# An adaLN block with an FFN: W2's fourth chunk handled last, modulation vectors on other engines, W1/W3 blocks in other slots

### What is the reference?

```python
B, S, D, H = 16, 512, 512, 2048            # float32
mod = silu(c) @ wmod                       # [16, 6*512]: sa, ca, ga, sb, cb, gb
ga, gb = (sign(v) * maximum(abs(v), 0.25) for v in (ga, gb))   # sign(0) taken as 1
h = layernorm(x) * (1 + ca) + sa
# attention: QKV = layernorm(h, gamma, beta) @ W_in + b_in; K, V rotated;
# A = 0.5 * sum over the sequence of cos_sim(K) * cos_sim(V) + 0.5; Y = (A * Q) @ W_out + b_out
x = x + ga * (Y + h)
h = layernorm(x) * (1 + cb) + sb
hidden = fwht(silu(h @ W1.T) * (h @ W3.T)) # Walsh-Hadamard over H = 2048, / sqrt(2048)
out = x + gb * (hidden @ W2.T)
```

### What does the change do?

W2's fourth chunk (m = 3) is transformed in slots 8 to 10 of the prologue, turned and copied in slot 13, mixed in slot 14 from another buffer, and its low half is made on VectorE at the start of iteration 0. The six modulation vectors are taken from PSUM by ScalarE, and the sign and the floor of the two gates are done by GpSimd. The bias of Q is made before slot 0 on TensorE and read in slot 3. Two blocks of W1/W3, not four, are split ahead, now into z1t's buffer; the others are split in slots 0 to 10 of iteration 0, two each in slots 0, 8, 9 and 10. The statistics of sample 1 come after the first `hidden`, and loads, bounds and scales move to earlier slots. Declarations of semaphores are left out of the diff.

```diff
-W13_SLOT = {4: 0, 5: 1, 6: 4, 7: 5, 8: 6, 9: 7, 10: 8, 11: 9, 12: 10, 13: 11, 14: 12, 15: 13}
+W13_SLOT = {2: 0, 3: 0, 4: 1, 5: 2, 6: 4, 7: 5, 8: 6, 9: 7, 10: 8, 11: 8, 12: 9, 13: 9, 14: 10, 15: 10}
 MODS = [1, 0, 2, 4, 3, 5]
...
 SPREADS = [(0, 1), (1, 2), (3, 3), (6, 2)]
-NORMS_13 = [(0, 0), (0, 1), (1, 0), (1, 1), (2, 0), (2, 1), (3, 0), (3, 1)]
+NORMS_13 = [(1, 0), (1, 1), (2, 0), (2, 1), (0, 0), (0, 1), (3, 0), (3, 1)]
...
         fw_buf = [room[0], room[1], w13_f32[:, 12288:14336], room[2]]
-        w2_cols = [room[2], room[0], room[0], room[0]]
+        w2_cols = [room[2], room[0], room[0], w2_raw[:, 3]]
         sq_buf = prod[:].rearrange("p t c k -> p t (c k)")
+        nat_first = z1t[:].rearrange("p h c s -> p (h c s)").rearrange("p (k h d) -> p k h d", k=4, h=2)
         nat_w13 = xb[:].rearrange("p t d -> p (t d)").bitcast(F16).rearrange("p (k h d) -> p k h d", k=4, h=2)
...
         bank = [ctx.enter_context(nc.psum_tensor(f"bank{k}", [P, 512], F32)) for k in range(2)]
-        spread_ps = [bank[1], bank[1], lin_ps, lin_ps]
+        spread_ps = [bank[1], bank[1], gate_ps, lin_ps]
...
-            return nat_w13[:, 2 * (j % 2) + w]
+            return (nat_first if j < BLOCKS_FIRST else nat_w13)[:, 2 * (j % 2) + w]
...
-            eng.wait_ge(w13_in[w][j % 2], 16 * (j // 2 + 1))
+            eng.wait_ge(w13_in[w][j % 4], 16 * (j // 4 + 1))
...
                 sp.dma_start_transpose(w13[:, j, w].rearrange("p h c k -> p (h c) k"),
-                                       w13_nat(j, w).rearrange("p h d -> p (h d)")).then_inc(w13_in[w][j % 2], 16)
+                                       w13_nat(j, w).rearrange("p h d -> p (h d)")).then_inc(w13_in[w][j % 4], 16)
...
             def store_mods(k, upto):
-                sp.wait_ge(mods_ready, upto)
+                sp.wait_ge(mod_read, upto)
+                if upto > 2:
+                    sp.wait_ge(gates_made, upto // 3)
                 for n in range(k, upto):
...
             sp.wait_ge(bias_made, 1)
-            sp.dma_start(cos2[:], cos_dram.rearrange("(t p) r -> p t r", p=P)).then_inc(tables_in, 16)
+            sp.dma_start(cos2[:], cos_dram.rearrange("(t p) r -> p t r", p=P)).then_inc(cos_in, 16)
+            sp.wait_ge(bias_made, 2)
+            sp.wait_ge(win_split, 1)
+            load_w13(sp, 1)
+            sp.wait_ge(win_split, 2)
+            load_w13(sp, 2)
             sp.wait_ge(mod_made, 6)
             load_w13(sp, 0)
-            sp.wait_ge(bias_made, 2)
-            load_w13(sp, 1)
             store_mods(3, 6)
-            sp.wait_ge(win_split, 2)
-            load_w13(sp, 2)
-            sp.wait_ge(mods_bound, 1)
+            sp.wait_ge(bounds, 3)
             sp.wait_ge(w2_turned, 3 * C)
...
             load_mods2(sp, 0)
+            turn_w13(sp, 0)
+            turn_w13(sp, 1)
             spill(0)
...
                 turn_h2(0, t)
-            turn_w13(sp, 0)
-            turn_w13(sp, 1)
             next_x(0)
...
             turn_w13(sp, 5)
+            for w in range(2):
+                w13_landed(sp, 2, w)
+                w13_landed(sp, 3, w)
             for t in range(T):
...
             load_mods2(sp, 1)
-            for j in range(6, 14):
+            for j in range(6, J):
                 turn_w13(sp, j)
             spill(1)
-            turn_w13(sp, 14)
-            turn_h2(1, 0)
-            turn_h2(1, 1)
-            turn_w13(sp, 15)
-            turn_h2(1, 2)
-            turn_h2(1, 3)
+            for t in range(T):
+                turn_h2(1, t)
             for w in range(2):
...
             def prep_bias_q():
-                pe.wait_ge(mod_read, 6)
+                pe.wait_ge(mod_read, 3)
                 for q in range(C):
...
                     pe.wait_ge(mod_read, k - 1)
+                if k == 4:
+                    pe.wait_ge(q_read, 1)
                 ps = (gate_ps, lin_ps)[k % 2]
...
-            def mix_w2(m):
+            def mix_w2(m, quarters=(0, 1, 2, 3)):
...
                 cols_of = lambda q: w2_cols[m][:, q * 512:(q + 1) * 512]
-                for q in range(4):
+                for q in quarters:
                     pe.wait_ge(w2_copied, C * (2 if m == 0 else m + 1))
...
             prep_mod(3)
+            prep_bias_q()
             mix_w2(1)
...
                 if j == 6:
+                    turn_bounds(2)
                     turn_w2(2)
                 if j == 7:
-                    prep_bias_q()
-                    mix_w2(2)
+                    spread_bounds(2)
+                    mix_w2(2, (0, 1))
                 if j == 8:
-                    turn_bounds(2)
+                    mix_w2(2, (2, 3))
+                if j == 12:
+                    turn_bounds(3)
+                if j == 13:
+                    spread_bounds(3)
                     turn_w2(3)
-                    spread_bounds(2)
-                if j == 9:
+                if j == 14:
                     mix_w2(3)
-                if j == 13:
-                    turn_bounds(3)
-                if j == 14:
-                    spread_bounds(3)
                 slot(j, None, 0)
...
             def prep_c():
-                dve.memset(ones_col[:], 1.0)
+                dve.memset(ones_col[:], 1.0).then_inc(ones_ready, 1)
                 dve.memset(ones_row[:], 1.0)
...
                 done(dve.tensor_copy(gb[:, 0:C * B], bank[1][:, 0:C * B]), c_copied)
-            def mod_value(m):
-                k = MODS.index(m)
-                dve.wait_ge(mod_made, k + 1)
-                ps = (gate_ps, lin_ps)[k % 2][0:B, :]
-                if k >= 3:
-                    dve.wait_ge(stored, 32 if k < 5 else 48)
-                row = mods[:, k % 3]
-                if m in (0, 3):
-                    done(dve.tensor_copy(row, ps), mod_read)
-                elif m in (1, 4):
-                    done(dve.tensor_scalar(row, ps, 1.0, None, ALU.add), mod_read)
-                else:
-                    dve.tensor_copy(row, ps)
-                    done(dve.tensor_scalar(mod_tmp, ps, 0.0, 2.0, ALU.is_ge, ALU.mult), mod_read)
-                    done(dve.scalar_tensor_tensor(row, row, -1.0, row, ALU.mult, ALU.max))
-                    done(dve.tensor_scalar(row, row, 0.25, None, ALU.max))
-                    done(dve.scalar_tensor_tensor(row, mod_tmp, -1.0, row, ALU.add, ALU.mult))
-                dve.sem_inc(mods_ready, 1)
...
                 done(dve.tensor_tensor(acol[:], qcol[:], qcol[:], ALU.mult))
-                done(dve.tensor_reduce(bound[:, 3:4], acol[:], AX.X, ALU.max), bounds)
+                done(dve.tensor_reduce(bound[:, 3:4], acol[:], AX.X, ALU.max))
...
             def mod_bounds():
+                dve.wait_ge(mod_read, 5)
                 for k, m in enumerate((4, 3)):
                     ins = dve.tensor_reduce(bound[0:B, 4 + k:5 + k], mods[:, MODS.index(m) % 3], AX.X, ALU.max, apply_absolute_value=True)
-                done(ins, mods_bound)
+                done(ins, bounds)
...
-            def w2_low(m):
-                for q in range(4):
+            def w2_low(m, quarters=(0, 1, 2, 3)):
+                for q in quarters:
                     dve.wait_ge(w2_hi, m * C + q + 1)
...
                 dve.tensor_tensor(prod[:, t, 0], kv_tmp[:, 0], kv_tmp[:, 1], ALU.add)
+                if isinstance(b, int) and b == 0 and t == 0:
+                    dve.wait_ge(cos_in, 16)
                 link(b, dve.tensor_tensor(kv_tmp[:, 0], kv_tmp[:, 0], kv_tmp[:, 1], ALU.subtract))
...
                     dve.tensor_copy(h2t[:].rearrange("p h c s -> p (h c s)"), h2n.rearrange("p h c s -> p (h c s)")).then_inc(h2_ready, 1)
-                if j == 15 and not (isinstance(b, int) and b == last):
+                if j == 15 and not (isinstance(b, int) and b in (0, last)):
                     x_stats(b, b + 1)
...
             transform_w2(0, 2)
-            mod_value(1)
             transform_w2(1, 0)
...
             transform_w2(1, 1)
-            mod_value(0)
             transform_w2(1, 2)
...
                     centre(0, 0)
-                if j == 7:
-                    prep_bias_q()
                 attend(j, 0)
...
                     w2_scale()
-                    mod_value(2)
                     win_low(0)
...
                     prep_bias()
-                    mod_value(4)
-                    dve.wait_ge(tables_in, 16 * TABLES)
+                    prep_bias_q()
+                    dve.wait_ge(tables_in, 32)
                 if j == 4:
                     w2_low(1)
+                    mod_bounds()
+                if j == 5:
+                    wout_low()
+                    top_bounds(2)
+                if j == 6:
+                    y_scales()
+                if j == 7:
+                    w2_low(2, (0, 1))
+                if j == 8:
                     transform_w2(3, 0)
-                    mod_value(3)
+                    w2_low(2, (2, 3))
+                    w13_bounds()
+                if j == 9:
                     transform_w2(3, 1)
```

(122 more changed lines are left out.)

### What did one profiled run look like?

One profiled execution on the slowest core, in us unless ns is written; L12 is line 12 of the kernel. 1 busy time (PEld: TensorE's weight loads), 2 busy tenths in 40 slices (PEclk: granted clock), 3 DMA queues, 4 the chain that ended last, 5 costly groups with the idle time before them and its releaser, 6 DMA issues.

```text
span 2862.3 us, 38058 instructions
## 1 busy us (share of the span) xinstructions
PE 2763.5 (97%) x12664; PEld 1259.9 (44%) x12664; DVE 1717.9 (60%) x4417; ACT 738.8 (26%) x1263; POOL 454.9 (16%) x516
## 2 busy tenths in 40 slices
PE   6758999999999999999999999999999999999999
PEld 2323444444444444444444444444444444444444
DVE  7767576574747557474755747475574747557411
ACT  5243322222222222222222222222222222212211
POOL 0001112121111212111121211112121111212111
PEclk9879999999999999999999999999999999999999
DMA  6424240110303011030302103030210303021110
GB/s 238 140 56 94 45 133 16 56 55 22 88 4 92 15 55 55 22 88 4 92 15 59 52 22 89 7 89 15 63 48 22 88 7 89 14 67 44 24 40 15
DMA packets 224666, 160.22 MB, mean 56 GB/s; under 512 B 175152, under 2 KB 176432, under 8 KB 221984
## 3 DMA queue, kind: packets, MB, share of 16 engines
q1 hardware_dynamic: 224544, 159.00, 19.7%
HBM read 83.27 MB, written 33.75 MB: 41 GB/s over the span
## 4 chain that ended last, share of the span: by engine, by line
PE 91%; DVE 4%; issue 1%; DMA 1%; ACT 1%; SPq 1%; POOL 0%; POOLq 0%; DVEq 0%; ACTq 0%
PE lin_ps L510 8%; PE lin_ps L511 8%; PE lin_ps L512 8%; PE gate_ps L510 7%; PE acc L535 7%; PE gate_ps L511 7%; PE gate_ps L512 7%; PE acc L536 7%; PE acc L537 7%; PE bank L510 7%; PE bank L511 7%; PE bank L512 7%; DMA xa<-in_L_attn_X 0%; PE bank L553 0%; DMA w<-in_L_attn_W_in 0%
## 5 line engine op out<-in xcount | busy, mean ns | idle before, releaser
L1407 POOL TENSOR_TENSOR hl<-hid,hl 128x512 f16<-128x512 f32 x256 | 309.9, 1211 | 1868.8 <-ACT hl L1247 1868.8
L1046 DVE SCALAR_TENSOR_TENSOR hid<-lin_ps,u,hid 128x512 f32<-128x512 f32 x256 | 192.0, 750 | 495.7 <-PE lin_ps L512 453.7
L510 PE MATMUL gate_ps<-h2t,w 128*128 128x512 f16 x1024 | 388.8, 380 | 7.7 <-DMA w<-xb 4.2
L510 PE MATMUL lin_ps<-h2t,w 128*128 128x512 f16 x1024 | 389.1, 380 | 6.8 <-DVE hid L1046 6.8
L511 PE MATMUL lin_ps<-h2t,w 128*128 128x512 f16 x1024 | 389.0, 380 | 0.0
L512 PE MATMUL lin_ps<-h2t,w 128*128 128x512 f16 x1024 | 388.9, 380 | 0.0
L511 PE MATMUL gate_ps<-h2t,w 128*128 128x512 f16 x1024 | 388.8, 380 | 0.0
L512 PE MATMUL gate_ps<-h2t,w 128*128 128x512 f16 x1024 | 388.7, 380 | 0.0
L535 PE MATMUL acc<-w2t,hl 128*128 128x512 f16 x1024 | 388.1, 379 | 0.5 <-DVE xb L1050 0.4
L536 PE MATMUL acc<-w2t,hl 128*128 128x512 f16 x1024 | 388.1, 379 | 0.0
L537 PE MATMUL acc<-w2t,hl 128*128 128x512 f16 x1024 | 388.1, 379 | 0.0
(11 more groups left out here) (244 smaller groups left out, 3530.0 us busy)
## 6 DMA issues: line engine op xcount, KB each, us to landing
xa<-in_L_attn_X SPq DMA_DIRECT2D x16, 1024.0 KB, 5.8
x_rows<-xa SPq DMA_DIRECT2D x64, 256.0 KB, 2.2
xb<-x_rows SPq DMA_DIRECT2D x16, 1024.0 KB, 5.9
block_out<-xb SPq DMA_DIRECT2D x64, 256.0 KB, 2.0
ca<-mod_rows SPq DMA_DIRECT2D x32, 256.0 KB, 4.7
sa<-mod_rows SPq DMA_DIRECT2D x32, 256.0 KB, 5.4
w<-in_L_ffn_W SPq DMA_DIRECT2D x8, 1024.0 KB, 7.6
w<-in_L_wmod SPq DMA_DIRECT2D x6, 1024.0 KB, 7.4
```

What stands on the lines that cost most here:

```text
L510: pe.matmul(ps, lh, rh, start=k == 0, stop=False)
L1046: dve.scalar_tensor_tensor(hid[:], lin_ps[:], u13[:, J + j:J + j + 1], hid[:], ALU.mult, ALU.mult).then_inc(hid_done, 1)
L1407: pool.tensor_tensor(hl[:, j % 2, 1], hid[:], hl[:, j % 2, 0], ALU.subtract).then_inc(lo_done, 1)
```

### How fast was the old version?

| | before |
|---|---|
| median of 3 runs | 2865.16 us (2864.37 to 2866.11) |
| the profiled execution: its own time | 2864.42 us |
| its span | 2862.3 us |
| TensorE matmul busy | 2763.5 us (97%) |
| VectorE busy | 1717.9 us (60%) |
| ScalarE busy | 738.8 us (26%) |
| GpSimd busy | 454.9 us (16%) |
| mean granted TensorE clock | 0.985 |
| chain that ended last | TensorE 91%, VectorE 4%, issue 1%, DMA 1%, ScalarE 1% |

### Faster or slower?

Faster: a run takes 0.82% less time than it did.

The kernel after took 2840.28 us, the median of 4 runs (2839.13 to 2842.16), against 2864.76 us for the kernel before (median of 4): 24.5 us less, a ratio of 0.9918 with a 95% interval of 0.9901 to 0.9935. The profiled execution took 2842.16 us, the longest of the four, with a span of 2840.4 us. The forecast was 2847 us with a range of 2834 to 2859 us.

A forecast was written before the change was run, and what follows sets the result against it. The prediction took the prologue ahead of iteration 0 to be bounded by VectorE's order of work. Its terms, 16 - 4 - 2 + 6.5 + 3 - 2, gave about 18 us earlier, 2847 us, range 2834 to 2859 us.

The forecast's parts named there:

- What bounds the place: From about 240 us TensorE hardly waits, so only how soon iteration 0 runs at TensorE's pace can move the time.
- Middle of the prologue: Slots 4 to 9: 16 us gained, less 4 us for the Q bias ahead of slot 0 and butterflies in slot 10.
- The vectors: Middle of the prologue: VectorE loses six modulation vectors, some fourteen operations of about 0.68 us, 9 us in all.
- The wait for the last V tile: Middle of the prologue: VectorE's 9.3 us wait, behind the Q bias and a mix, should go too.
- The fourth chunk on TensorE: Middle of the prologue: only the chunk's VectorE butterflies were counted, six operations of 1.22 us or 7 us, leaving slots 4 and 5.
- End of the prologue: Slot 13 loses 2.73 us of low halves; fourth chunk's turn and mix precede the first W1/W3 matmul: net loss 2 us.
- Iteration 0: Start of the main loop: 6.5 us from a vanished wait, plus 3 for a warm TensorE, less 2 for a new wait.
- The warm TensorE: Iteration 0: a TensorE already warm gives some 3 us.
- The waits for blocks of W1/W3: Iteration 0: blocks 2 and 3, split after the statistics, bring a transpose wait about 2 us more than before.
- The strongest way to a slower time: Prologue: ScalarE's norms or GpSimd's gates delay W1/W3 loads and slot 8 waits; 2872 us; chance of slower 0.05.
- the vanished 6.5 us wait: Iteration 0: TensorE's 6.51 us wait for `hid` behind the statistics goes.

### Why was the prediction right on the outcome and wrong on where the time came from?

The change made the kernel 24.5 us faster; 18 us were forecast, and the range held the time. The main cause is the handling of W2's last two chunks: the fourth chunk is transformed, turned and mixed late, and the third chunk's mix is cut in two. With that part alone undone the changed kernel took 2856.5 us, 16.2 us more. The last blocks of W1/W3, split two a slot and done by slot 10, are next: with them one a slot up to slot 13, and the DMA queue in its old order, it took 2848.18 us, 7.9 us more. The modulation vectors off VectorE are worth 2.7 us by the medians (2843.02 us with them back) and 0.8 us by the spans of the traces, and the later statistics nothing (2840.12 us with them ahead of the first `hidden`). That only two blocks are split ahead, and not four, costs time: with four ahead the changed kernel took 2837.0 us, 3.3 us less. By the medians these parts together make 23.5 us of the 24.5.

**What bounds the place.** The prediction said that from about 240 us on TensorE hardly waits, that the iterations do not change, and that only their start counts. For iteration 1 and later that held: matmul busy time is 2763.5 us before and 2762.6 us after, and at iteration 1's first W1/W3 matmul the lead is 20.9 us of the 21.9 us between the spans. But iteration 0 is no such iteration yet; see the points on it below.

**Middle of the prologue: 16 us less 4 forecast, 20 measured.** The copy of h2t into place, which opens iteration 0, came 20.1 us earlier. With the W2 part undone it fell back by 19.7 us. So it was that part nearly alone, where the prediction took its 16 us from the six modulation vectors (9 us), the fourth chunk's butterflies (7 us) and the 9.3 us wait for the last V tile. Three sizes were off:

- The vectors. Fourteen operations left VectorE, but ahead of the first V tile it then waited 4.1 us for TensorE, and that tile was read only 0.9 us earlier: some 2.7 us of 9 were had.
- The wait for the last V tile. It shrank from 9.3 to 5.0 us and did not vanish. The Q bias and half of the third chunk's mix no longer stand ahead of that tile, but the other half waits for ScalarE's copies, which stand behind norms whose load ScalarE waited 7.95 us for. The halving accounts for some 4.4 us of the 19.7, an estimate from the traces (9.3 us of mix ahead of the tile with the part undone, 4.9 without).
- The fourth chunk on TensorE, which is the term that was mis-sized. The prediction counted its VectorE work alone. Between the last K tile and the first output tile stood TensorE's turn (3.65 us) and mix (7.1 us), and both held up the Q tiles: 40.5 us with the chunk there, 28.3 us without it.

**End of the prologue: a net loss of 2 us forecast.** Four low halves (2.73 us) left slot 13, but the stretch from the first output tile to the copy took 31.1 us in both kernels: a butterfly step of the fourth chunk (2.4 us) and two low halves (1.4 us) now stand in it. The chunk's turn and mix came ahead of the first W1/W3 matmul. The mix started only 2.4 us before the copy, at half clock, after TensorE had been idle for 13.2 us shortly before (granted clock 0.53 from 180 to 200 us). It took 9.9 us, and the step from the copy to the first W1/W3 matmul grew from 1.3 to 7.5 us: 6.2 us lost (4.8 and 4.9 in the traces of two other kernels with the same prologue). The mechanism was named, its price was two to three times too small. The Trainium skill's page "TensorE: Matmul & The Clock Gate" (What's actually happening) has the array at 1.2 GHz when idle and at 2.4 GHz when kept busy; the trace agrees, with pairs of the mix 1.7 us apart at first and 0.86 us at its end.

**Iteration 0: plus 6.5, plus 3, less 2 forecast, 2.5 measured.** From the first W1/W3 matmul to that of slot 5 the lead grew by 2.5 us only (13.9 to 16.4 us). TensorE's 6.51 us wait for VectorE's `hidden` is gone. The later statistics are one half of that: with them ahead of `hidden` again a wait of 3.30 us came back. The other half is the load of x: in the kernel before, sample 1's x was requested at 216.86 us, behind the transposes of blocks 0 and 1, and VectorE waited 6.05 us for it; after, it is requested at 193.45 us, as those blocks were transposed in slots 9 and 10. The warm TensorE came as forecast: by the granted clock, what the kernel before lost to the slower clock was 2.2 us over 216 to 223 us (0.69) and 2.2 us over 233 to 243 us (0.78); after, it is 0.4 and 1.3 us over 210 to 230 us (0.96 and 0.87). Against both stand three new waits: 3.84 us for block 2, 1.4 us for sample 1's transposed z1 and 1.1 us for GpSimd's low half of `hidden`. The wait for block 2 takes back what the later statistics give, so that with the statistics ahead the time was the same.

**The waits for blocks of W1/W3: read at the wrong place.** The prediction priced the new wait as 2 us more than one that was there before. But the kernel before had no wait for transposes of blocks at slots 2 and 3. Its only ones, 4.2 us in two, stood at slots 14 and 15, at 379 and 388 us. The change removes them: TensorE's lead over the kernel before grew from 16.4 us at slot 5 to 20.9 us at iteration 1. In the medians the part is 7.9 us; the trace with the blocks late again shows 4.3 us of it as two waits and a stretch at the slower clock, which the kernel before did not have there, and the rest has no cause shown. No term of the sum held this gain. It and the chunk's share made up for the vectors, the loss at the end and the new waits. The forecast came within 7 us of the time by terms of which only the warm start and the vanished 6.5 us wait had their size, so its closeness is in good part luck.

**The strongest way to a slower time** was that ScalarE's norms or GpSimd's gates hold up the W1/W3 loads and slot 8 waits for them. GpSimd took 8.4 us for a gate's vector where VectorE had spent 3.2 us, but only the DMA queue waited for it, for 0.2 us. In slot 8 VectorE waited 1.2 us for the last norms. The order of causes was the reverse: a late load held ScalarE, and through it the mix and the last V tile, for which VectorE waited the 5.0 us above.

### What carries over to other kernels?

Price a piece of setup on every engine that it passes through, and look at what stands behind it in each queue: here a chunk's VectorE work was 7 us, and its turn and mix in TensorE's queue cost 12.3 us between the last K tile and the first output tile. Place it where no queue has critical work behind it; just ahead of the main loop its last step was on the path again. Work that is taken off an engine which waits in the same stretch buys little (2.7 of 9 us here). And before a wait in a summed row is put in a sum, find the instruction and the time that it belongs to.

### What did the runs show of the hardware?

After waits of nearly the same length, 2.63 us in the kernel before (at 378.86 us) and 2.61 us in the kernel with the late blocks (at 361.95 us), TensorE went on at full clock in one (0.38 us a matmul, granted clock 1.00 over 370 to 380 us) and at half clock in the other (0.59 us, 0.83 over 360 to 370 us). In these two kernels a wait of this length cost the clock once and once not. For a gate's vector, five GpSimd operations on 16 rows of 512 elements took 1.3 to 2.1 us each, where VectorE's five took 0.4 to 0.7 us.
